# Cross-attention pair on eight cores: the last two weights staged in one buffer, and the list of steps laid out anew

**Profile.** How to read it: one execution, slowest core, us unless ns; L and a number is a source line. 1 busy time by engine, 2 the same in 40 slices (tenths; PEclk the granted TensorE clock), 3 DMA queues, 4 the chain that set the end, 5 groups by cost and what they waited for, 6 DMA issues and landing times.

```text
span 299.1 us, 7263 instructions; the slowest of 8 cores (294.1 to 299.1 us)
## 1 busy us (share of the span) xinstructions
PE 278.6 (93%) x2842; PEld 244.1 (82%) x2842; DVE 186.5 (62%) x573; ACT 137.9 (46%) x311; POOL 60.5 (20%) x109
## 2 busy tenths in 40 slices
PE   5789899988899999989999999999999998899997
PEld 3588699767799988968999988898987887686875
DVE  4844577654327887865359787654498986217733
ACT  2644334682231276754322586654321267344760
POOL 2608436000039100000264000000390001040000
PEclk9999889699999999999999999999999999999999
DMA  7977684028738312562275311504583002570001
GB/s 213 286 251 159 167 195 130 20 65 201 173 92 206 86 25 50 115 188 66 48 189 126 83 71 39 137 24 97 116 190 72 23 2 61 105 168 4 5 2 41
DMA packets 22052, 32.10 MB, mean 107 GB/s; under 512 B 5596, under 2 KB 17338, under 8 KB 22011
## 3 DMA queue, kind: packets, MB, share of 16 engines
q1 hardware_dynamic: 17442, 22.66, 29.6%
q0 software_dynamic: 3552, 7.83, 11.3%
q10 hardware_dynamic: 1024, 1.15, 1.4%
HBM read 11.93 MB, written 0.57 MB: 42 GB/s over the span
## 4 chain that ended last, share of the span: by engine, by line
PE 68%; DVE 12%; DMA 10%; SPq 5%; ACT 4%; issue 2%; POOL 0%; DVEq 0%; POOLq 0%
PE ring_banks L1015 37%; PE outputs_pair L1168 8%; PE ring_banks L1145 7%; PE ring_banks L1129 7%; PE ring_banks L1025 4%; SPq L385 4%; DVE row_max L801 4%; DMA prob<-in_w_v_ip_dram 4%; DMA wq<-in_Wq_dram 3%; DVE prob L818 2%; ACT prob L608 2%; DMA xT_in<-in_xT_dram 2%; DMA ctx_in<-in_ctxT_dram 2%; PE ring_banks L1276 2%; PE outputs_pair L1129 1%
## 5 line engine op out<-in xcount | busy, mean ns | idle before, releaser
L1015 PE MATMUL ring_banks<-w_hi,ctx_hi 128*125 128x320 f32 (+1 forms) x128 | 41.8, 326 | 2.9 <-issue 1.6
L1145 PE MATMUL ring_banks<-q_st,k_st 103*125 103x224 f32 x240 | 43.0, 295 | 0.9 <-DVE k_lo L771 0.3
L818 DVE TENSOR_TENSOR prob<-ring_banks,semT 125x448 f32<-125x448 f32 x60 | 34.3, 618 | 10.5 <-PE ring_banks L1145 8.3
L1129 PE MATMUL ring_banks<-k_st,q_st 96*112 96x376 f32 (+1 forms) x130 | 38.2, 356 | 2.7 <-DVE row_max L806 0.9
L1168 PE MATMUL outputs_pair<-prob,val 125*17 125x112 f32 x1280 | 38.4, 265 | 2.2 <-ACT prob L608 1.9
L1015 PE MATMUL ring_banks<-w_lo,ctx_hi 128*125 128x320 f32 (+1 forms) x128 | 39.9, 312 | 0.0
L1015 PE MATMUL ring_banks<-w_hi,ctx_lo 128*125 128x320 f32 (+1 forms) x128 | 39.8, 311 | 0.0
L1145 PEld LDWEIGHTS ring_banks<-q_st,k_st 103*125 103x125 f32 x240 | 33.9, 191 | 6.6 <-issue 3.6
L608 ACT ACTIVATE prob<-prob 125x448 f32<-125x448 f32 x60 | 32.7, 577 | 12.9 <-DVE prob L818 12.7
L806 DVE CUSTOM_DVE_ANT_0 ring_banks<-ring_banks,sem_f 112x298 f32<-112x298 f32 x80 | 37.3, 466 | 0.0
L1168 PEld LDWEIGHTS outputs_pair<-prob,val 125*17 125x17 f32 x1280 | 29.2, 99 | 8.6 <-ACT prob L608 3.9
(11 more groups left out here) (145 smaller groups left out, 478.7 us busy)
## 6 DMA issues: line engine op xcount, KB each, us to landing
ctx_in<-in_ctxT_dram SPq DMA_DIRECT2D x4, 752.0 KB, 4.7
k_st<-k_hi POOLq DMA_DIRECT2D x16, 141.0 KB, 2.9
k_st<-k_hi SPq DMA_DIRECT2D x16, 141.0 KB, 2.5
q_st<-q_hi SPq DMA_DIRECT2D x24, 84.0 KB, 2.3
k_st<-k_hi POOLq DMA_DIRECT2D x16, 94.0 KB, 3.3
k_st<-k_hi SPq DMA_DIRECT2D x16, 94.0 KB, 3.0
q_st<-q_hi SPq DMA_DIRECT2D x24, 56.0 KB, 2.2
wq<-in_Wq_dram SPq DMA_DIRECT2D x2, 576.0 KB, 9.9
```

The costliest lines, as they stand in the source:

```text
L818: nc.vector.tensor_tensor(prob[0:CT, n % 2, c * GROUP_W:(c + 1) * GROUP_W].rearrange("p (h s) -> p h s", h=4), bank(b, "exp", 0, g, c)[0:C ...
L1015: last = nc.tensor.matmul(dst, *terms[t], start=(t == 0), stop=(t == n - 1))
L1129: last = nc.tensor.matmul(t[0:S, 0:TP], q_st[place][0:rows, p, r * S:r * S + S], k_st[place][0:rows, p, :], start=True, stop=True)
L1145: last = nc.tensor.matmul(t[0:CT, r * PAIR_W:r * PAIR_W + PAIR_W], k_st[place][0:K_EXP, p, c * CT:c * CT + CT], q_st[place][0:K_EXP, p, :] ...
```

**Timings so far.**

| | us |
|---|---|
| time before, median of 3 runs | 301.38 (301.05 to 301.5) |
| the profiled execution's own time | 300.86 |
| its span, slowest core (core 3) | 299.1 |
| spans of the eight cores | 294.1 to 299.1 |
| TensorE matmuls busy | 278.6 (93%) |
| VectorE busy | 186.5 (62%) |
| ScalarE busy | 137.9 (46%) |
| GpSimd busy | 60.5 (20%) |

**Reference program.**

```python
def _L0_xattn_ref(hidden_states, encoder_hidden_states, spatial_mask, Wq, Wk, Wv, Wk_ip, Wv_ip, Wout, bout):
    ...
    text = encoder_hidden_states[:, :TEXT_LEN]
    ip = encoder_hidden_states[:, TEXT_LEN:]
    q = hidden_states @ Wq
    ...
    text_out = jnp.einsum('bhqk,bhkd->bhqd', probs, v_h)
    ...
    text_probs = jax.nn.softmax(jnp.einsum('bqc,bkc->bqk', q, k_text) * scale, axis=-1)
    q_sem = jnp.einsum('bqk,bkc->bqc', text_probs, text)
    sem = jnp.einsum('bqc,bnc->bqn', q_sem, ip) * scale
    fused = scores + SEM_SCALE * sem[:, None, :, :]
    ip_probs = jax.nn.softmax(fused, axis=-1)
    ip_probs = ip_probs * spatial_mask[None, None, :, None]
    ...
    hs = text_out + IP_SCALE * ip_out
    out = hs @ Wout + bout
    out = out + residual
    return out

def _L1_xattn_ref(hidden_states, encoder_hidden_states, bbox, w_q, w_k, w_v, w_k_ip, w_v_ip, w_out, b_out):
    ...
    out_text = _sdpa(q, k, v)
    mask_ip = _ip_mask(bbox, B, S, hidden_states.dtype)
    out_ip = _merge_heads(_sdpa(q, k_ip, v_ip, mask=mask_ip))
    out = out_text + IP_SCALE * out_ip
    out = out @ w_out + b_out
    out = out + residual
    return out
```

**Change tried.**

- A new function `stage_of` gives the staging area of each half. The first twelve halves keep theirs; the last four (weights 6 and 7) take turns in the three areas of `wo`, and a load waits for the half that used its area last.
- The raw image tokens `ip_in` are loaded into `att` instead of `prob`.
- The first sums of the first batch wait for the first six weights alone, and no longer for the last two nor for the split of the image tokens.
- The list has the same steps in a new order. Shown are the first 13 lines of each; the rest is moved in the same manner, by a few places.

```diff
@@ -49,54 +49,54 @@
 ORDER = """
-0.ctx.0.0 0.ctx.0.1 0.qs.0.0 0.weight.0 0.ctx.0.2 0.warm.0 0.ks.0.0 0.weight.1 0.kt.0 0.weight.2 0.k.0.0 0.k.0.1 0.weight.3
-0.k.0.2 0.weight.4 0.q.0 0.v.0.0 0.gram.0 0.v.0.1 0.tp.0 0.tpn.0 0.begin.v.0.2 0.tpT.0 0.v.0.2 0.sem.0 0.semT.0 0.max.0.0
-0.max.0.1 0.max.0.8 0.ks.0.1 0.max.0.9 0.max.0.2 0.ks.0.2 0.ks.0.3 0.max.0.3 0.weight.5 0.aux.0 0.aux.1 0.max.0.10
-0.begin.k.1.0 0.qs.0.1 0.max.0.11 0.max.0.4 0.begin.v.0.3 0.max.0.5 0.qs.0.2 0.qs.0.3 0.load.15 0.load.13 0.load.12 0.load.14
-0.v.0.3 0.max.0.6 0.max.0.7 0.max.0.16 0.k.1.0 0.mT.0.0 0.weight.6 0.max.0.17 0.begin.k.1.1 0.max.0.18 0.max.0.19 0.max.0.12
-0.k.1.1 0.max.0.13 0.weight.7 0.begin.v.1.0 1.next 0.max.0.14 0.max.0.15 0.v.1.0 0.begin.v.1.1 0.ones.0 0.mT.0.1 0.ip.1
-0.masks.0 0.v.1.1 0.v.1.2 0.ipk.1 0.mask.1 0.residual.0 0.exp.0.0.0 0.exp.0.0.1 0.exp.0.0.2 0.exp.0.1.0 0.ks.1.0 0.exp.0.1.1
-0.exp.0.1.2 0.ks.1.1 0.exp.0.2.0 0.pv.0.0 0.exp.0.2.1 0.exp.0.2.2 0.pv.0.1 0.exp.0.3.0 0.exp.0.3.1 0.ipkT.1 0.wo.0
-0.exp.0.3.2 0.pv.0.2 0.exp.0.4.0 0.exp.0.4.1 0.exp.0.4.2 0.ks.1.2 1.ctx.0.0 0.pv.0.3 1.ctx.0.1 0.ks.1.3 0.pv.0.4 0.oT.0.0
-0.wq.1 0.extra 0.oT.0.1 0.oT.0.2 0.kip 1.ctx.0.2 0.masked 1.kt.0 0.ipv.1 0.hsT.0 1.qs.0.0 0.qs.1.0 0.qs.1.1 1.v.0.0 0.out.0
-1.q.0 0.xT.1 1.k.0.0 0.q.1 1.k.0.1 1.k.0.2 0.qs.1.2 1.v.0.1 0.max.1.0 0.max.1.8 1.tp.0 1.begin.v.0.2 0.max.1.2 0.max.1.10
-1.tpn.0 1.v.0.2 0.qs.1.3 0.max.1.4 1.gram.0 1.ks.0.0 0.max.1.6 0.max.1.16 1.qs.0.1 1.ks.0.1 1.begin.v.0.3 0.max.1.18 1.qs.0.2
-1.v.0.3 0.max.1.12 1.tpT.0 0.mT.1.0 0.max.1.14 1.sem.0 1.begin.k.1.0 0.mT.1.1 1.max.0.0 1.max.0.1 1.k.1.0 1.max.0.8
...
+0.qs.0.0 0.ctx.0.0 0.ctx.0.1 0.weight.0 0.ctx.0.2 0.warm.0 0.weight.1 0.kt.0 0.weight.2 0.k.0.0 0.k.0.1 0.weight.3 0.qs.0.1
+0.k.0.2 0.qs.0.2 0.ks.0.0 0.weight.4 0.q.0 0.v.0.0 0.ks.0.1 0.gram.0 0.v.0.1 0.tp.0 0.begin.v.0.2 0.load.13 0.tpn.0 0.tpT.0
+0.v.0.2 0.ks.0.2 0.sem.0 0.max.0.0 0.qs.0.3 0.max.0.1 0.max.0.8 0.ks.0.3 0.semT.0 0.weight.5 0.begin.k.1.0 0.aux.1 0.load.12
+0.max.0.9 0.max.0.2 0.begin.v.0.3 0.max.0.3 0.max.0.10 0.max.0.11 0.k.1.0 0.max.0.4 0.begin.k.1.1 0.max.0.5 0.max.0.6 0.v.0.3
+0.max.0.7 0.max.0.16 0.k.1.1 0.aux.0 0.mT.0.0 0.max.0.17 0.begin.v.1.0 0.max.0.18 0.weight.6 0.residual.0 0.max.0.19
+0.max.0.12 0.ones.0 0.ip.1 0.load.14 0.v.1.0 0.max.0.13 0.begin.v.1.1 0.v.1.1 0.exp.0.0.0 0.wq.1 0.load.15 0.max.0.14
+0.max.0.15 0.v.1.2 0.exp.0.0.1 0.exp.0.0.2 0.masks.0 0.mT.0.1 0.weight.7 0.ipk.1 0.exp.0.1.0 0.exp.0.1.1 0.pv.0.0 0.mask.1
+1.next 0.exp.0.1.2 0.ks.1.0 0.exp.0.2.0 0.wo.0 0.exp.0.2.1 0.exp.0.2.2 0.exp.0.3.0 0.pv.0.1 0.exp.0.3.1 0.exp.0.3.2 0.pv.0.2
+0.exp.0.4.0 0.exp.0.4.1 0.extra 0.ks.1.1 0.exp.0.4.2 0.ipkT.1 0.pv.0.3 0.pv.0.4 1.ctx.0.0 0.oT.0.0 0.oT.0.1 1.ctx.0.1
+0.ks.1.2 0.oT.0.2 1.ctx.0.2 0.ipv.1 1.kt.0 0.hsT.0 0.kip 1.v.0.0 0.out.0 1.q.0 0.xT.1 1.k.0.0 0.q.1 0.ks.1.3 1.k.0.1 1.k.0.2
+1.v.0.1 0.max.1.0 1.tp.0 0.max.1.8 1.tpn.0 1.qs.0.0 1.qs.0.1 1.gram.0 0.max.1.2 0.max.1.10 0.qs.1.0 1.tpT.0 0.qs.1.1
+1.begin.v.0.2 0.max.1.4 1.v.0.2 0.masked 0.max.1.6 0.qs.1.2 1.begin.v.0.3 0.max.1.16 1.sem.0 0.max.1.18 1.v.0.3 0.mT.1.0
+0.max.1.12 0.max.1.14 1.qs.0.2 1.begin.k.1.0 1.k.1.0 0.mT.1.1 1.max.0.0 1.max.0.1 1.begin.k.1.1 1.k.1.1 1.max.0.8 0.exp.1.0.0
...
 """
@@ -252,11 +252,16 @@
         stage = [t[:, n * STAGE_W:(n + 1) * STAGE_W].rearrange("p (k c) -> p k c", k=KH) for t, count in
                  ((prob_flat, 4), (wo[:].rearrange("p l k c -> p (l k c)"), 3)) for n in range(count)]
         STAGES = len(stage)
+        MIDDLE = 2 * 6
+
+        def stage_of(n):
+
+            return n % STAGES if n < MIDDLE else 4 + (n - MIDDLE + 1) % 3
         LOADS = [(w, h) for w in range(len(WEIGHTS)) for h in range(2)]
 
-        ip_in = prob_flat[:, 4 * STAGE_W:4 * STAGE_W + KD * IPN].rearrange("p (k t) -> p k t", k=KD)
         ip_hi = q_st[1][:, 0, 0:KD * IPN].rearrange("p (k t) -> p k t", k=KD)
         ip_lo = q_st[1][:, 1, 0:KD * IPN].rearrange("p (k t) -> p k t", k=KD)
+        ip_in = att[:].rearrange("p g a s -> p (g a s)")[:, C:C + KD * IPN].rearrange("p (k t) -> p k t", k=KD)
 
         aux_in = val[0:NMASK + 2, 1, :, :].rearrange("p u c -> p (u c)")[:, 0:2 * TP].rearrange("p (a t) -> p a t", a=2)
 
@@ -431,9 +436,13 @@
             def load_weight(n):
                 if n >= STAGES:
 
-                    sp.wait_ge(weight_lo_done, n - STAGES + 1)
+                    user = [m for m in range(n) if stage_of(m) == stage_of(n)][-1]
+                    if user < 2 * LATE:
+                        sp.wait_ge(weight_lo_done, user + 1)
+                    else:
+                        sp.wait_ge(late_lo_done, user - 2 * LATE + 1)
                 w, h = LOADS[n]
-                sp.dma_start(stage[n % STAGES], weights[WEIGHTS[w]][:, h * KH:(h + 1) * KH, :]).then_inc(weight_loaded[n], 16)
+                sp.dma_start(stage[stage_of(n)], weights[WEIGHTS[w]][:, h * KH:(h + 1) * KH, :]).then_inc(weight_loaded[n], 16)
 
 
             load(0)
@@ -534,7 +543,7 @@
 
                 for n in (2 * w, 2 * w + 1):
                     act.wait_ge(weight_loaded[n], 16)
-                    copy(half_weight(w_hi, n), stage[n % STAGES]).then_inc(weight_hi_done, 1)
+                    copy(half_weight(w_hi, n), stage[stage_of(n)]).then_inc(weight_hi_done, 1)
 
             def ctx_split(b, c):
                 if c == 0:
@@ -720,7 +729,7 @@
 
                 for n in (2 * w, 2 * w + 1):
                     dve.wait_ge(weight_hi_done, n + 1)
-                    nc.vector.tensor_tensor(half_weight(w_lo, n), stage[n % STAGES], f32(half_weight(w_hi, n)), ALU.subtract)\
+                    nc.vector.tensor_tensor(half_weight(w_lo, n), stage[stage_of(n)], f32(half_weight(w_hi, n)), ALU.subtract)\
                       .then_inc(weight_lo_done, 1)
 
             def ones():
@@ -878,8 +887,8 @@
                 elif kind == "exp" and step[1] == 0:
                     if b == 0 and step[2:] == (0, 0):
 
-                        dve.wait_ge(*split_done(len(WEIGHTS) - 1))
-                        dve.wait_ge(ip_lo_done, 1)
+                        dve.wait_ge(weight_lo_done, 2 * LATE)
+                        dve.wait_ge(*split_done(MIDDLE // 2 - 1))
                         dve.wait_ge(side_loaded, 16)
                     sums(b, *step[2:])
                 elif kind == "pv" and (b, step[1]) == (B - 1, 1):
@@ -956,7 +965,7 @@
                             pool.wait_ge(keys_seen, 1)
                         else:
                             pool.wait_ge(late_lo_done, n - 2 * LATE)
-                        nc.gpsimd.tensor_tensor(half_weight(w_lo, n), stage[n % STAGES], f32(half_weight(w_hi, n)),
+                        nc.gpsimd.tensor_tensor(half_weight(w_lo, n), stage[stage_of(n)], f32(half_weight(w_hi, n)),
                                                 ALU.subtract).then_inc(late_lo_done, 1)
                 if step == ("kip",):
```

More of the change, by code:

```diff
@@ L61 @@
-0.wq.1 0.extra 0.oT.0.1 0.oT.0.2 0.kip 1.ctx.0.2 0.masked 1.kt.0 0.ipv.1 0.hsT.0 1.qs.0.0 0.qs.1.0 0.qs.1.1 1.v.0.0 0.out.0
-1.q.0 0.xT.1 1.k.0.0 0.q.1 1.k.0.1 1.k.0.2 0.qs.1.2 1.v.0.1 0.max.1.0 0.max.1.8 1.tp.0 1.begin.v.0.2 0.max.1.2 0.max.1.10
-1.tpn.0 1.v.0.2 0.qs.1.3 0.max.1.4 1.gram.0 1.ks.0.0 0.max.1.6 0.max.1.16 1.qs.0.1 1.ks.0.1 1.begin.v.0.3 0.max.1.18 1.qs.0.2
-1.v.0.3 0.max.1.12 1.tpT.0 0.mT.1.0 0.max.1.14 1.sem.0 1.begin.k.1.0 0.mT.1.1 1.max.0.0 1.max.0.1 1.k.1.0 1.max.0.8
-1.begin.k.1.1 1.max.0.9 1.k.1.1 1.max.0.2 0.exp.1.0.0 0.exp.1.0.1 1.max.0.3 0.exp.1.0.2 0.exp.1.1.0 1.max.0.10 1.ks.0.2
@@ new lines @@
+1.begin.v.0.2 0.max.1.4 1.v.0.2 0.masked 0.max.1.6 0.qs.1.2 1.begin.v.0.3 0.max.1.16 1.sem.0 0.max.1.18 1.v.0.3 0.mT.1.0
+0.max.1.12 0.max.1.14 1.qs.0.2 1.begin.k.1.0 1.k.1.0 0.mT.1.1 1.max.0.0 1.max.0.1 1.begin.k.1.1 1.k.1.1 1.max.0.8 0.exp.1.0.0
+1.max.0.9 0.exp.1.0.1 0.exp.1.0.2 0.exp.1.1.0 1.qs.0.3 1.max.0.2 1.max.0.3 0.exp.1.1.1 0.exp.1.1.2 1.max.0.10 0.pv.1.0
+1.max.0.11 1.max.0.4 0.exp.1.2.0 0.exp.1.2.1 1.max.0.5 0.exp.1.2.2 0.pv.1.1 1.max.0.6 1.max.0.7 0.exp.1.3.0 1.max.0.16
+0.pv.1.2 1.mT.0.0 1.max.0.17 0.exp.1.3.1 1.max.0.18 1.semT.0 1.max.0.19 0.exp.1.3.2 0.exp.1.4.0 1.max.0.12 0.exp.1.4.1
@@ new lines @@
+1.max.0.13 0.exp.1.4.2 1.max.0.14 1.extra 0.pv.1.3 0.pv.1.4 1.max.0.15 1.exp.0.0.0 1.exp.0.0.1 1.exp.0.0.2 1.masked 1.v.1.0
+2.next 1.mT.0.1 1.exp.0.1.0 1.exp.0.1.1 1.exp.0.1.2 0.oT.1.0 0.oT.1.1 1.exp.0.2.0 0.qs.1.3 0.oT.1.2 1.pv.0.0 1.pv.0.1
+1.exp.0.2.1 1.exp.0.2.2 1.begin.v.1.1 0.hsT.1 1.exp.0.3.0 1.exp.0.3.1 1.v.1.1 1.ks.1.0 1.ks.0.0 1.exp.0.3.2 1.exp.0.4.0
+1.pv.0.2 1.exp.0.4.1 1.exp.0.4.2 1.ks.0.1 0.out.1 1.pv.0.3 1.pv.0.4 0.store.1 1.ks.0.2 1.oT.0.0 1.ks.1.1 1.oT.0.1 1.oT.0.2
+1.ks.0.3 1.ks.1.2 2.qs.0.0 2.q.0 2.qs.0.1 1.residual.0 1.hsT.0 1.v.1.2 1.ks.1.3 2.ctx.0.0 2.ctx.0.1 1.out.0 1.kip 2.ctx.0.2
@@ new lines @@
+2.kt.0 1.xT.1 2.k.0.0 1.q.1 1.qs.1.0 2.k.0.1 2.k.0.2 1.qs.1.1 2.v.0.0 1.max.1.0 2.tp.0 1.max.1.8 2.tpn.0 2.gram.0 1.qs.1.2
```

(26 more changed lines are left out.)

**Effect.** New time over old: 0.9947, so faster.

The changed kernel takes 299.6 us (median), beside 301.31 us for the kernel before in the same sessions. The ratio is 0.9947, with a 95% interval of 0.9921 to 0.9973: 0.5% faster, about 1.6 us.

A forecast was written before the change was run, and what follows sets the result against it. TensorE was taken to set the pace in the slowest core's first 100 us and hardly idle later; gains of 0.95 + 0.5 = about 1.4 us took 301.4 to 300.0 us, between 297.2 and 302.2 us in 8 cases of 10.

The forecast's parts named there:

- Step 1: At 81.35 us, layer 1: TensorE's 0.95 us wait for the second query matrix goes, all counted as gained.
- Step 2: At 54 to 60 us: low clock after waits on VectorE's sums loses 1.95 us; steadier mix brings back 0.5 us.
- Step 3: Before the first product with the output weights: the 1.10 us gap probably stays, nothing counted.
- Step 4: Before layer 1's first maxima: masks behind the first query stack cost 1.2 us; 302.6 us if both gains fail.
- the likeliest case: Whole kernel: gains of 0.95 and 0.5 us come, no cost for the masks counted, giving 300.0 us.
- SyncE's queue held until the image values are ready: Layer 1's remaining key stacks wait behind it; some 15 us of slack before the maxima, so no price expected.

**Why the prediction was right in time and wrong in its parts.**

The forecast was 300.0 us and the kernel takes 299.6 us; a gain of 1.4 us was forecast, and about 1.6 us was measured. The direction and the size came true, but the sum that led there did not hold term by term.

**The main cause of the measured outcome.** Two effects of the new list largely cancel. In the mean of eight cores of one profiled execution each, the kernel before needed 45.2 us from its first text scores to its first output product, and the changed kernel needs 41.3 us for the same matmuls. Of these 3.9 us, 2.1 us are lost clock, 1.7 us of it a drop at 33 to 42 us that all eight cores had and none has now, and 1.8 us are scores and maxima that follow each other more closely. Against it stand the mask rows of layer 1, which now go out too late: TensorE waits 0.9 to 2.1 us for them in all eight cores, and the clock falls behind that wait in some. With the masks alone issued one query stack earlier the kernel took 296.5 us and not 299.6 us; by the ratios to the kernel before, 0.9837 and 0.9947, the late masks cost about 3.3 us (an estimated 1.5 to 5 us from the two intervals). Over the timed executions the mean span of the eight cores went from 295.6 to 294.3 us, and to 291.1 us with the masks put right; the lost clock (the span times one minus the mean granted clock) went from 3.4 to 3.1 and to 1.6 us.

The masks' part is shown by that run. For the clock's part, moving some key products and half of a value product forward in the kernel before removed the drop in all eight cores, but the ratio was 0.9977 (0.9940 to 1.0015), so the time is not shown to follow. The new staging with the old list gave 0.9976 (0.9937 to 1.0014). With the exponentials of layer 0 behind all maxima, the image tokens' split late and the old staging, but the rest of the list as changed, the kernel took 307.5 us, more than the kernel before. That shows that the parts of the new list need each other, and not how much each is worth; read from the lists and not shown by a run of its own, the key products moved forward are missing later unless other work takes their place. What brings the scores and maxima closer together, and how much belongs to the early exponentials, is open.

**Step 1, the second query matrix: right in kind, but the size of one core.** All 0.95 us of TensorE's wait for the second query matrix on the slowest core were counted as gained. The wait is gone. But in the kernel before it stood in only three of eight cores (0.95, 0.54 and 0.16 us), and the stretch between the first output product and the second queries shrank by 0.3 us in the mean (6.0 to 5.7 us).

**Step 2, the clock: the right mechanism, the wrong place and a quarter of the size.** 0.5 us were counted for the low clock of the slowest core between 54 and 60 us. In the mean of all cores that stretch held 0.3 us of lost clock. It was put down to waits for VectorE's sums, and the trace bears that out only in part: from 51.3 to 55.3 us that core had a granted clock of 0.81 with TensorE 3.84 of 4.00 us busy and no recorded wait in the 4 us before, and the recorded waits for VectorE's sums between 45 and 62 us are 0.3 us. The drop that mattered stood at 33 to 42 us in every one of the eight cores and cost 1.7 us in each, and in the changed kernel it is in none. In core 4 of the kernel before the granted clock was 0.85 and 0.58 of full speed from 33 to 39 us, after gaps of 0.50 and 0.61 us between the first maxima; with half a key product between them it was 1.00 and 1.00. Moving only such key products and half of a value product forward in the kernel before left the clock at 1.00 there in all eight cores. The drop is to TensorE's lower level, 0.50 of full speed or 1.2 GHz, entered after thin work. The Trainium skill, "TensorE: Matmul & The Clock Gate", section "HAM oscillation — how this bites in real kernels", tells of a matmul kernel whose clock falls back to the lower level behind each of its waits for DMA. The rows here agree on the fall behind idle time, with starts of the same matmuls 0.31 us apart after the gaps and 0.17 us apart at full clock, though one of the two gaps here was a wait for VectorE and both are only 0.50 and 0.61 us long.

**Step 3, the output weights: the gap ahead of their first product was to stay, and on average it did.** It went from 1.10 to 0.29 us on the slowest core, but another core of the changed kernel has 1.95 us, and the mean of eight cores is 0.4 us in both. In each such gap the product begins 0.1 us after the first half of the weights has landed. With the masks put right it is what the slowest core is made of: the half was 7.2 us on its way there, with 2.57 us of gap and 1.7 us of lost clock.

**Step 4, the masks: named as the way to the other side, and it happened.** Issued behind the first query stack of layer 1, they were expected to land 1.2 us after TensorE wanted them, if the worst came. The step was sized well: the stretch ahead of the first maxima of layer 1 grew by 1.3 us in the mean (8.1 to 9.4 us). The landing, estimated at 2.5 us, is not in the trace, but the maxima begin 3.5 to 3.7 us after the masks' issue, which itself takes 0.8 us. In all eight cores TensorE waits 0.9 to 2.1 us there; the profile gives the reason as "issue", and it took an experiment to put a name to it. With only the masks issued ahead of the first query stack of layer 1, the wait went and the kernel took 296.5 us, a ratio of 0.9837 (0.9783 to 0.9892). The forecast went wrong in treating this as an alternative and not as a term of the sum, and in leaving out the clock: over the timed executions 1.5 us of the 3.2 us by which the mean span fell are clock, about as much as the wait itself. So one entry of the list is worth about 3.3 us, twice the whole net gain of the change.

**Why the number came out.** With the masks in time, the changed kernel is faster by 1.6% or 4.9 us (a ratio of 0.9837), where 1.4 us were counted: what is gained ahead of the first output product was underrated by 3.5 us. The late masks were left out of the likeliest case, and they cost about 3.3 us. The two errors cancelled, and that the sum met the measured time is luck.

**SyncE's queue held until the image values are ready: no price, as forecast.** Three of the four key stacks of layer 1 went out from 68.2 to 74.5 us behind it on the slowest core; with the masks issued first, the maxima at 86.11 us had no wait with the same order of those stacks.

**What to carry to other kernels.**

Look at the granted clock of every core in short stretches before pricing a new order of work: a drop that all cores share is a term of the sum, and one that a single core has may stand in another core in the next execution. Compare the profiled execution with the timed ones too, in mean span and mean clock: here the profile showed 3.5 us of gain in the mean and the timed executions 1.3 us. Where one engine's results pace TensorE one by one, put halves of long products between the paced ones, and look at what is left to run where they stood before; then price each new gap as its own length and possibly the same again in clock. And where a list is laid out anew, follow each small transfer that the next stage needs, such as masks, through its issuing queue: if it lands late in the arithmetic of the forecast, it belongs in the likeliest case.

**What the runs showed of the hardware.**

A gap does not decide by its length alone whether the clock falls. Ahead of the first maxima of layer 1 in the changed kernel, a core with a gap of 2.13 us lost 3.4 us of TensorE time afterwards and one with 1.32 us lost 1.7 us, while four cores with 1.48 to 1.61 us kept full clock. The same holds at the output weights: with the masks put right the clock fell in two cores, after 2.57 and 1.86 us, and in the changed kernel it did not after 1.95 us.

How long a fallen clock stays low varies between cores that run the same work. In the kernel with the exponentials behind all maxima it stayed at 0.50 from 54 to 66 us in the slowest core, behind a wait of 3.8 us, although the profile calls TensorE 2.53 to 3.00 us busy in each 3 us; another core, behind a wait of 2.5 us at the same place, lost only 1.7 us. After the late masks of the changed kernel, where long key and value products follow, the clock of the slowest core was back after about 7 us.

A busy TensorE in the profile can hide waits. Both kernels show it busy for 93% of the span, and the recorded waits between the first text scores and the first output product are 3.8 us in both; yet the scores and maxima there took 10.3 us from start to start in one and 8.5 us in the other.
